# Expert rows of the second half of the tokens: added by TensorE into the accumulating bank

### Which function is being tuned?

```python
x = x + tanh(g_xattn[0]) * _L0_xattn_ref(_layernorm(x), ctx_768, ...)
x = x + tanh(g_ffn[0]) * _L0_ffn_ref(_layernorm(x), ...)      # the change is in this sum
x = x + tanh(g_xattn[1]) * _L1_xattn_ref(_layernorm(x), ctx_768, ...)
...
# in _L0_ffn_ref
out = y[route_idx, jnp.arange(n)] * route_p[:, None]
```

### Which lines change?

VectorE adds `yg` to `xs` for tiles 0 to 3 only, and GpSimd for none. For tiles 4 to 7 TensorE multiplies the transferred rows by the identity, as one product of 512 columns in f32, into bank 7, behind the one-hot sums that are there already; VectorE's addition out of that bank is the only one left for those tiles. The fillers around it go from 6, 10 and 6 to 5, 7 and 6. The counts of semaphores that GpSimd's two operations had raised are 2 lower (`X_POOL`).

```diff
-X2_DVE = 6
-X_POOL = (None, 3, 6, 7)
+X_POOL = (None, 1, 4, 5)
...
 # GpSimd
-            last = slice(X2_DVE, T)
-            pool.wait_ge(d_yg[1], 16)
-            nc.gpsimd.tensor_tensor(yg[:, last, :], yg[:, last, :], spread(pg[:, last], D), ALU.mult).then_inc(s["pool_chain"], 1)
-            pool.wait_ge(s["pool_chain"], 1)
-            nc.gpsimd.tensor_tensor(xs[:, last, :], xs[:, last, :], yg[:, last, :], ALU.add).then_inc(s["pool_chain"], 1)
...
 # TensorE, to_tokens
-                                          start=(j == MC0 and t % HT == 0), stop=(j == SLOT_TILES - 1 and t % HT == HT - 1))
-                    if j == SLOT_TILES - 1 and t % HT == HT - 1:
+                                          start=(j == MC0 and t % HT == 0), stop=(j == SLOT_TILES - 1 and t == HT - 1))
+                    if j == SLOT_TILES - 1 and t == HT - 1:
                         mm.then_inc(s["acc_psum"], 1)
...
-            keep_clock(6, 0)
-            pe.wait_ge(s["x2_ready"], X2_DVE + HT)
-            keep_clock(10, 0)
-            pe.wait_ge(s["x2_ready"], X2_DVE + T)
+            pe.wait_ge(d_yg[1], 16)
+            nc.tensor.matmul(bank[7][:], ident, yg[:, HT:T, :].rearrange("p t d -> p (t d)"), start=False,
+                             stop=True).then_inc(s["acc_psum"], 1)
+            keep_clock(5, 0)
+            pe.wait_ge(s["x2_ready"], 2 * HT)
+            keep_clock(7, 0)
+            pe.wait_ge(s["x2_ready"], 3 * HT)
             keep_clock(6, 0)
             transpose_half(2, 2, 0)
             keep_clock(5, 0)
             gmax(4, P, am[:, 3:4], 7)
...
 # VectorE
-            for b in range(B):
-                dve.wait_ge(d_yg[b], 16)
-                for t in range(b * HT, min((b + 1) * HT, X2_DVE)):
-                    v.scalar_tensor_tensor(out=xs[:, t, :], in0=yg[:, t, :], scalar=pg[:, t:t + 1], in1=xs[:, t, :],
-                                           op0=ALU.mult, op1=ALU.add).then_inc(s["x2_ready"], 1)
+            dve.wait_ge(d_yg[0], 16)
+            for t in range(HT):
+                v.scalar_tensor_tensor(out=xs[:, t, :], in0=yg[:, t, :], scalar=pg[:, t:t + 1], in1=xs[:, t, :],
+                                       op0=ALU.mult, op1=ALU.add).then_inc(s["x2_ready"], 1)
             for b in range(B):
                 dve.wait_ge(s["acc_psum"], b + 1)
                 for t in range(b * HT, (b + 1) * HT):
-                    if t < X2_DVE:
+                    if t < HT:
                         dve.wait_ge(s["x2_ready"], t + 1)
-                    else:
-                        dve.wait_ge(s["pool_chain"], 2)
                     v.scalar_tensor_tensor(out=xs[:, t, :], in0=bank[6 + b][:, t % HT * D:(t % HT + 1) * D], scalar=pg[:, t:t + 1],
                                            in1=xs[:, t, :], op0=ALU.mult, op1=ALU.add).then_inc(s["x2_ready"], 1)
-                dve.wait_ge(s["x2_ready"], X2_DVE + (b + 1) * HT)
+                dve.wait_ge(s["x2_ready"], (b + 2) * HT)
                 ln_stats(2, b)
                 negative_means(b)
```

### What did one profiled run look like?

How to read it: one execution, slowest core, us unless ns; L and a number is a source line. 1 busy time by engine, 2 the same in 40 slices (tenths; PEclk the granted TensorE clock), 3 DMA queues, 4 the chain that set the end, 5 groups by cost and what they waited for, 6 DMA issues and landing times.

```text
span 173.8 us, 3353 instructions
## 1 busy us (share of the span) xinstructions
PE 161.2 (93%) x1051; PEld 111.7 (64%) x1051; DVE 132.3 (76%) x458; ACT 86.0 (49%) x213; POOL 65.7 (38%) x73
## 2 busy tenths in 40 slices
PE   7999999999999989999999888999989988889974
PEld 5764678758665979999999335564325435346753
DVE  0585498897978479977663986753889999999992
ACT  3025876769447234333330183312399455667821
POOL 0224574000300777777760530000000265896830
PEclk9999999999999999999999999999999999999999
DMA  5999800000111876777513000000000000000102
GB/s 180 379 346 334 227 0 2 2 4 0 60 60 18 241 240 189 227 224 200 148 45 124 0 2 0 4 0 0 2 0 0 4 0 0 2 0 0 30 17 77
DMA packets 8658, 14.73 MB, mean 85 GB/s; under 512 B 945, under 2 KB 4145, under 8 KB 8513
## 3 DMA queue, kind: packets, MB, share of 16 engines
q1 hardware_dynamic: 7696, 12.44, 23.2%
q0 software_dynamic: 800, 1.64, 3.3%
q10 hardware_dynamic: 144, 0.43, 0.8%
HBM read 12.15 MB, written 2.36 MB: 84 GB/s over the span
## 4 chain that ended last, share of the span: by engine, by line
PE 45%; DVE 31%; issue 6%; DMA 6%; ACT 6%; POOL 5%; SPq 0%; DVEq 0%; POOLq 0%; ACTq 0%
PE bank L648 6%; PE bank L835 5%; PE bank L719 4%; PE bank L846 4%; POOL y_tokens L340 3%; PE bank L695 3%; PE bank L1030 3%; DVE st L1094 2%; DMA xs<-in_x 2%; DVE hmax L1523 2%; DMA h1T<-y_tokens 2%; PE bank L746 2%; PE bank L737 2%; PE bank L709 2%; DVE xn L1117 2%
## 5 line engine op out<-in xcount | busy, mean ns | idle before, releaser
L648 PE MATMUL bank<-ph 128*128 128x512 f16 x169 | 42.7, 379 | 1.1 <-DVE xs L1426 0.8
L310 POOL TENSOR_TENSOR rs<-ve,mhalf 128x4 f32<-128x4 f32 x8 | 8.4, 1045 | 60.6 <-DVE ve L1101 60.6
L648 PEld LDWEIGHTS bank<-ph 128*128 128x128 f16 x169 | 16.0, 99 | 16.7 <-DVE xs L1426 1.7
L327 POOL DMA_INDIRECT xg<-x_tokens,idx x13 | 13.6, 1045 | 14.1 <-DVE idx L1297 10.4
L846 PE MATMUL bank<-w,hT 128*128 x120 | 16.0, 276 | 0.7 <-ACT hT L502 0.7
L835 PE MATMUL bank<-xgT,w1t 128*128 128x128 f32 x120 | 16.2, 278 | 0.0
L846 PEld LDWEIGHTS bank<-w,hT 128*128 128x128 f32 x120 | 14.6, 192 | 0.9 <-issue 0.9
L835 PEld LDWEIGHTS bank<-xgT,w1t 128*128 128x128 f32 x120 | 14.6, 192 | 0.1
L340 POOL DMA_INDIRECT y_tokens<-xg,tok_of x12 | 12.7, 1060 | 3.7 <-issue 2.7
L394 ACT ACTIVATE xgT<-bank 128x128 f32<-128x128 f32 x15 | 4.2, 277 | 18.9 <-PE bank L827 15.1
L1326 DVE TENSOR_SCALAR hT<-bank,w1t 128x128 f32<-128x128 f32 x30 | 9.1, 344 | 5.6 <-PE bank L835 5.5
(11 more groups left out here) (291 smaller groups left out, 365.3 us busy)
## 6 DMA issues: line engine op xcount, KB each, us to landing
w1t<-in_moe_w1x SPq DMA_DIRECT2D x15, 322.0 KB, 3.8
pl<-in_pk_l SPq DMA_DIRECT2D x1, 1284.5 KB, 8.9
pf<-in_pk_f SPq DMA_DIRECT2D x1, 560.0 KB, 10.1
xs<-in_x SPq DMA_DIRECT2D x2, 256.0 KB, 4.4
y_tokens<-blank SPq DMA_DIRECT2D x1, 512.0 KB, 11.1
x_tokens<-xn SPq DMA_DIRECT2D x2, 256.0 KB, 2.0
h1T<-y_tokens SPq DMA_DIRECT2D x2, 256.0 KB, 3.2
pa<-in_pk_a ACTq DMA_DIRECT2D x1, 420.0 KB, 3.6
```

The costliest lines, as they stand in the source:

```text
L327: nc.gpsimd.indirect_dma_start(out=xg[:, t, :], out_offset=None, in_=x_tokens, in_offset=bass.IndirectOffsetOnAxis(ap=idx[:, t:t + 1], axi ...
L648: nc.tensor.matmul(bank[k][:].rearrange("p (a b) -> p a b", b=P), HF("ones"), HF("ones").unsqueeze(1).broadcast_to([P, 4, P]), start=True, ...
```

### How long did it take before?

| | |
|---|---|
| median of 3 runs | 175.83 us (175.6 to 176.51) |
| the profiled execution's own time | 175.58 us |
| its span in the profile | 173.8 us |
| granted clock of TensorE | 1.0 in the whole span |
| TensorE busy | 161.2 us (93%), 1051 instructions |
| VectorE busy | 132.3 us (76%), 458 instructions |
| ScalarE busy | 86.0 us (49%), 213 instructions |
| GpSimd busy | 65.7 us (38%), 73 instructions |
| chain that ended last | PE 45%, DVE 31%, issue 6%, DMA 6%, ACT 6%, POOL 5% |

### What happened to the run time?

New time over old: 0.9927, so faster.

| | before | changed |
|---|---|---|
| median | 175.76 us (175.34 to 178.18, 10 runs) | 174.58 us (174.34 to 176.07, 10 runs) |
| ratio | | 0.9927, 95% interval 0.9901 to 0.9953 |
| profiled execution, own time | 175.58 us | 174.96 us |
| its span in the profile | 173.8 us | 172.6 us |
| granted clock of TensorE | 1.0 | 1.0 |

The change makes the kernel 0.7% faster. The medians hold every execution and the ratios leave out those that ran in the chip's slower state, so a ratio is not the quotient of the two medians beside it.

The account below looks back on a forecast made before the run. The prediction took VectorE, fed by the transfers of yg, as the bound. Taking 1.2 us off 175.83 gave 174.6, and a little kept back for TensorE made it 174.7 us, between 174.2 and 175.5.

Parts of the forecast that it names:

- The additions out of the first bank start 1.2 us earlier: On VectorE, the four additions out of the first half's bank follow the first four at about 95.35 instead of 96.58.
- the removed 0.97 us: On VectorE, adding tiles 4 and 5 from 95.68 takes 0.97 us; the change removes it and the wait ahead.
- The product takes 0.99 us and has 1.2 us to spare: On TensorE, the added f32 product runs from about 95.7 to 96.7; VectorE needs its bank only near 97.9.
- TensorE's stream just fits: Product, 18 fillers, transposes and 5 fillers take 6.7 us, freeing TensorE at 102.4; the next product's input comes near 102.55.
- The gain reaches the end: Behind the stretch, nothing later waits for a transfer that would not move along, so 1.2 us comes off 175.83.
- The way to end slower: Late transfers or TensorE's tighter stream make VectorE wait for the second half's bank: 176.2 us; slower had chance 0.05.

### Why was the prediction right?

The prediction said 174.7 us, and 174.58 was measured (ratio 0.9927, 0.9901 to 0.9953), 1.2 us less than the 175.76 of before. A second comparison gave 174.91 against 175.89 us, with a ratio of 0.9965 whose interval (0.9924 to 1.0005) reaches to no gain. The executions of either kernel fall into a lower group and one some 2 us above. Between the lower groups the gain is 1.25 us in the first comparison and 0.91 in the second. Its size by time is therefore known only roughly; the traces show where it comes from.

The main cause: the stretch from VectorE's first addition of transferred rows to the product with which TensorE comes back onto the chain fell from 9.52 to 8.27 us. VectorE is busy for 0.97 us less in it, as the second half's rows are now added by TensorE, and no longer waits 0.28 us for them. The rest of the kernel is 70.02 us before and 70.03 after. In four traces of kernels that have TensorE add the second half's rows, and whose fillers do not run over, the stretch is 8.26 or 8.27 us, whether the rows landed at 94.3 or at 96.4.

Point by point:

- **The additions out of the first bank start 1.2 us earlier, at about 95.35.** They start at 95.36 against 96.58. Right.
- **What the removed 0.97 us is.** The prediction took it as the price of two additions. It is not that: with the order changed, away from GpSimd's multiplication, the two took 0.60 us. The other 0.37 us is the stretching of one of them, which ran beside GpSimd's multiplication of the same transfer's rows: 0.70 us instead of 0.35, ending 0.15 us behind it. With all of GpSimd's share put on VectorE, in the old order, eight additions took 2.19 us, so the four of the second half cost 1.05, only 0.15 more than the 0.90 of two beside GpSimd (each from the start of the first to the start of the next instruction). The sum did not suffer, as it went by the measured row.
- **It matters that the work leaves VectorE, and less that the first half goes first.** The prediction did not part these. With the order alone changed (and the changed kernel's fillers), the stretch shortened by 0.37 us, to 9.15, about what the wait had cost. With all eight additions on VectorE and the rows there in time, it was 9.32, which is 1.05 more than in the changed kernel. The 0.28 us of waiting is a matter of the execution: it was in the one trace of before, and not in that of the kernel with eight additions.
- **The product takes 0.99 us and has 1.2 us to spare.** It took 1.02, from 95.86 to 96.88, and VectorE read its bank at 97.84, which is 0.96 to spare. It began 0.16 us later than said, behind the last one-hot product. With five fillers put ahead of it the kernel took 174.83 us, no more than the changed kernel's spread.
- **TensorE's stream just fits.** It was said to be free at 102.4, with the next product due at 102.55. The last filler ended at 102.28 and the product came at 102.57. Eight more fillers made the stretch 1.07 us longer, 9.34, and cost 1.23 us in the median; TensorE came 1.1 us after its input was ready. With only the four that the change had taken out put back, the kernel took 175.4 us in the median, but its trace, one with a late landing, shows no delay. Its six lower executions have a median of 174.86, so it is open what those four alone cost when the rows land early.
- **The gain reaches the end.** It did, within 0.01 us by the traces.
- **The way to end slower: late transfers, or TensorE's stream, make VectorE wait for the second bank, and 0.4 us more than the gain is lost.** That 0.4 had no working behind it. The transfers did land late in two traces of the changed kernel's kind, by 1.8 and 2.1 us for the first half. VectorE did not wait for the second bank there: the first half lands late as well, and the product kept 1.77 us to spare. A late landing lengthens the execution, but the stretch stays at 8.27 us. No trace of the kernel before has a late landing, so that the gain is kept there is shown by the times alone: the upper executions of the second comparison have medians of 176.78 and 178.30 us.

Left open: why the rows land late in some executions. In the two late traces the last scatter took 4.08 and 4.24 us to land, and in five others 2.25 or 2.26, two of them of kernels with the same code ahead of it. The two late traces are of executions in the upper group (176.23 and 176.77 us), and that late landings make this group is likely, not shown.

On the interference, the Trainium skill ("SBUF — State Buffer", section "Who interferes with whom") says that a VectorE instruction with two SBUF inputs contends with a GpSimd instruction that reads SBUF, and that one with at most one SBUF input, outside the two-port modes, does not. Both halves agree with the traces of before and changed: the addition of two SBUF tensors grew from 0.35 to 0.70 us beside GpSimd, and the four additions that take one operand from PSUM took 1.11 us beside it and 1.12 without it. Which engine is held up, and for how long, differs: with the order alone changed, an addition of two SBUF tensors ran its usual 0.34 us inside a GpSimd operation of 128x4 that also reads SBUF, and that operation took 1.15 us instead of 1.04.

### What carries over to other kernels?

Work shared out to GpSimd was not free for VectorE here, where both read SBUF at that moment: compare the length of VectorE's instruction beside it with its length alone before you count the share as a saving. Where rows are to be added to something that already passes through an accumulating bank, a product by the identity adds them for one product's time on TensorE (1.02 to 1.12 us here for 512 columns in f32), and VectorE does one pass instead of two. When the waits of an engine with fillers move earlier, count its whole stream against the new time of its next product: here 0.29 us was left, and eight fillers too many took 1.07 us of the 1.25 gained in this stretch. When the executions of a kernel fall into groups, compare group with group before you read a median.

### What did the runs show of the hardware?

- Two VectorE additions beside a GpSimd operation cost nearly as much (0.90 us) as four without one (1.05). In both traces where this happened one addition was stretched, from 0.35 to 0.70 us, and ended 0.15 us after GpSimd's operation.
- Beside a GpSimd operation of 128x4 the same addition kept its 0.34 us, and the GpSimd operation took 1.15 us instead of 1.04.
- The last of the scatters to memory took 2.25 or 2.26 us to land in five traces and 4.08 and 4.24 in two. The first landing of the fetch behind it took 2.9 us in these two and 2.7 to 3.5 in the others, so the moment at which VectorE can start moved by about 2 us between executions.
